# One-hots of the three mean layers: one VectorE instruction for four tiles, in eight places by parity

## The chip, the cores and the metric

The kernel runs on one core of one Trainium2 chip. The metric is the time of one execution in device microseconds; lower is better. Five engines work beside each other: TensorE (PE in the profile, its weight loads PEld), VectorE (DVE), ScalarE (ACT), GpSimd (POOL) and SyncE (SP). GpSimd issues the indirect DMAs that gather rows from HBM.

## The reference

The program is a graph network on 3125 nodes with 256 features and 50,000 edges that are sorted by destination. What the change touches is its first part, three layers of mean aggregation:

```
def _sage_conv(x, src, dst, Wl, bl, Wr, num_nodes):
    msg = x[src]
    agg = segment_sum(msg, dst, num_segments=num_nodes)
    deg = segment_sum(ones, dst, num_segments=num_nodes)
    mean = agg / maximum(deg, 1.0)[:, None]
    return einsum('nd,od->no', mean, Wl) + bl + einsum('nd,od->no', x, Wr)
h = relu(_sage_conv(xn, ...W1...)); h = relu(_sage_conv(h, ...W2...)); h = _sage_conv(h, ...W3...)
x = x + h + mix(xn)
```

The rest (a linear attention beside these layers, a feed-forward of chosen tokens, a graph attention layer, a second mixing layer and a mixture of experts) is the same in both kernels. Destinations are drawn as 3125·u², so early blocks of nodes receive many edges and late ones few.

## The kernel before

Nodes are cut into 25 blocks of 125 (`NB`, `P`). Edges are cut into tiles of 128 and groups of four tiles (`U` = 4). The first two blocks (`ND` = 2) are summed with a dense matrix of counts. The other 23 are summed from gathered rows, in each of the three layers `L`:

- **GpSimd** (lines 599 to 620) gathers a group with four indirect DMAs, one for each tile of 128 edges, into a ring of five groups (`AS`). It reads the row numbers from `idxc` in SBUF, into which a small copy (L599) moves them. It waits for `s_free`, that PE has left the group's place. It issues whole rounds of five groups: 75 groups a layer.
- **SyncE** (L480) turns the landing of a group's four DMAs into `s_landed`, for which PE waits.
- **VectorE**, `one_hots(b, q)` (L869 to L873), makes for each tile a matrix of 128 edges by 125 nodes in bf16, which is 1 where the edge's destination is the node: `tensor_scalar` adds the block's offset `boff` to `iota` and compares with the destination `dstf`. There are four places, one for each tile of a group. Each instruction waits on `s_summed`: the tile of the group before that used its place, or the one behind that, must have been multiplied.
- **TensorE**, `add(b, q, first)` (L1593 to L1605), multiplies each tile's one-hot with the gathered rows, three matmuls a tile (rows are kept as three bf16 parts), into the block's sum.

One call of `one_hots` and one of `add` is a *visit* here: one group for one block. A group whose edges cross from one block into the next is visited for both. There are 93 visits a layer, 279 in all. Late blocks have three visits, the first ones up to eight.

Each engine has its own program and runs the same loop over blocks (`layer`, `body`), with no scheduler. The order in a block `b` is:

- VectorE: the one-hots of the first visit; `mean(b - 1)` (sum over count); in layers 0 and 1 `split(b - 2)` and `follow(b - 2)`; the one-hots of the other visits, in a loop; in layer 2 `follow(b - 2)` here, a chain of twelve instructions (L836 to L939) that normalises the rows and adds them.
- TensorE: `add` of the first visit; transposes of the block before; in layer 2 a transpose and a small product for the router; `add` of the other visits, in a loop; a matmul with zeros that closes the sum (L1654); the products of the block before with the weights (L1666 to L1694).

Before a layer's gathers begin, GpSimd waits until the table of the layer before is stored in HBM, and until its own last gathers have landed.

In a later part, the graph attention layer (L1121 to L1155), VectorE makes its one-hots with `tensor_tensor` (L1148) from a moved row `iotab` (L1155), while GpSimd gathers with the same kind of DMA (L641). Before the layers, VectorE makes one-hots of four tiles with one `tensor_tensor` (L777) when it builds the counts.

Of the kernel before, what the change touches and what calls it, by code (L numbers as in the profile page):

```python
# [8 lines left out]
BF16 = mybir.dt.bfloat16  # L9
ALU = mybir.AluOpType  # L10
# [31 lines left out]
def build(nc, I, out):  # L42
# [12 lines left out]
    with ExitStack() as ctx:  # L55
# [176 lines left out]
        srcf = flat[:, 5192:5192 + NG * U]  # L232
        stages = [t.bitcast(BF16).rearrange("p (r k d) -> p r k d", r=5, k=3) for t in (wB[0:P, 0:1920], wB[0:P, 1920:3840], bigk[0:P, 3125:5045], bigv[0:P, 0:1920], bigq[0:P, 0:1920])]
        rests = bigk[0:P, 5045:5045 + 5 * D].rearrange("p (r d) -> p r d", r=5)
        ohb = oh[:, :, :].rearrange("p u n -> p (u n)")[:, 0:U * P // 2].bitcast(BF16).rearrange("p (u n) -> p u n", u=U)
        counts = [bigk[0:P, k * N:k * N + N] for k in range(ND)]
        adjr = wB[0:P, 0:NB * P].rearrange("p (c n) -> p c n", c=NB)
        adjs = bigq[0:P, 0:NB * P].rearrange("p (c n) -> p c n", c=NB)
# [142 lines left out]
        def relative_range(eng, b):  # L381

            return [eng.value_load(qrel[0:1, k, ds(b, 1)], min_val=0, max_val=NB * NG) for k in range(2)]
# [15 lines left out]
        def sums_of(L, b):  # L399

            return PS[0:P, ds((L * NB + b) % 2, 1), 0:D + 1].rearrange("p a n -> p (a n)")
# [243 lines left out]
        def _(dve):  # L645
# [197 lines left out]
            for L in LAYERS:  # L843
# [10 lines left out]
                if L == 2:  # L854
# [11 lines left out]
                    for c in range(KC):  # L866
                        dve.tensor_copy(Mx[:, c, :], B[4 + c][:, 0:D]).then_inc(s_ctx_w, 1)

                def one_hots(b, q):  # L869
                    for u in range(U):  # L870

                        dve.wait_ge(s_summed[L], (q + (b - ND)) * (U - 1) + max(u, 1))
                        dve.tensor_scalar(ohb[:, u, :], iota[:, :], boff[:, ds(b, 1)], dstf[:, ds((q + base) % NG * U + u, 1)], ALU.add, ALU.is_equal).then_inc(s_onehot[L], 1)  # L873

                def mean(b):

# [78 lines left out]
                def body(b, sums, rows_, after, later):  # L955
                    gathered = sums and not (isinstance(b, int) and b < ND)
                    if gathered:
                        q0, q1 = relative_range(dve, b)
                        one_hots(b, q0)
                    if rows_:  # L960
                        mean(b - 1)
                        if L == 1:

                            dve.wait_ge(s_context, b)
                            dve.tensor_tensor(ek[:, :], blk(k_all, b - 1), kmb[:, :], ALU.subtract).then_inc(s_k_shifted, 1)
                    if after and L < 2:
                        split(b - 2)
                        follow(b - 2)
                    if gathered:
                        with dve.If(q1 > q0 + 1):  # L970
                            with dve.Fori(q0 + 1, q1) as q:
                                one_hots(b, q)
                    if after and L == 0:
                        follow_q(b - 2)
                    if after and L == 2:
                        follow(b - 2)
# [158 lines left out]
            def edges(b, q, nb, nq):  # L1135
                n = q + b
                if nb is not None:
                    masks(nb, nq)
                w = wh[:, ds(n % 2 * U, U), :]
                dve.wait_ge(s_edge_w, n * 4 + 3)  # L1140
                dve.tensor_tensor(w[:, :, 0:D].rearrange("p u (h f) -> p u h f", h=4), G[:, ds(q % AHEAD * U, U), 0:D].rearrange("p u (h f) -> p u h f", h=4),  # L1141
                                  w[:, :, D:GW].rearrange("p u (h f) -> p u h f", f=1).broadcast_to((128, U, 4, 64)), ALU.mult).then_inc(s_edge_w, 1)

                dve.wait_ge(s_block_iota, b + 1)
                for u in range(0, U, 2):

                    dve.wait_ge(s_summed[3], n * U + u + 2)
                    dve.tensor_tensor(oh[:, u:u + 2, :], iotab[:, ds(b % 2, 1), :].broadcast_to((128, 2, P)),  # L1148
                                      dstf[:, ds(q % NG * U + u, 2)].rearrange("p (u n) -> p u n", n=1).broadcast_to((128, 2, P)), ALU.is_equal).then_inc(s_onehot[3], 1)
                if nb is not None:  # L1150
                    weights(nb, nq)
# [356 lines left out]
        def _(pe):  # L1508
# [55 lines left out]
            pe.wait_ge(s_bias_parts, 29)  # L1564
            pe.wait_ge(s_consts, 21)
            for L in LAYERS:
                pe.sem_inc(s_summed[L], U - 1)
                if L:
                    pe.sem_inc(s_free[L], AS)
                if L == 0:  # L1570
# [21 lines left out]
                def add(b, q, first):  # L1592
                    pe.wait_ge(s_landed[L], q + 1)  # L1593
                    for u in range(U):
                        pe.wait_ge(s_onehot[L], (q + (b - ND)) * U + (u + 1))
                        S = sums_of(L, b)
                        row = lambda lo, hi: Gs[:, ring(q, u), lo:hi].rearrange("p a d -> p (a d)")
                        pe.matmul(S, ohb[:, u, :], row(2 * D, 3 * D + 1), start=first and u == 0, stop=False, skip_group_check=True)  # L1598
                        for k in range(2):
                            m = pe.matmul(S[:, 0:D], ohb[:, u, :], row(k * D, k * D + D), start=False, stop=False, skip_group_check=True)  # L1600
                        if u:
                            m.then_inc(s_summed[L], 1)
                        elif not first:

                            m.then_inc(s_free[L], 1)  # L1605
# [339 lines left out]
```

## Time and profile before

| | us |
|---|---|
| runs shown, median of 3 | 2945.57 (2943.97 to 2949.18) |
| profiled execution: its own time | 2949.82 |
| profiled execution: span of the trace | 2948.1 |
| DVE busy in the span | 1646.5 (56%) |
| PE busy | 2269.8 (77%) |
| POOL busy | 1395.2 (47%) |
| one-hots of the mean layers, L873, 1116 instructions | 339.5 busy |

The shares are means over the whole program. The mean layers' gathers run from 258.5 to 1580.5 us of the span; layer 1's begin at 696 and layer 2's at 1101. In the groups of the page, "busy" is the union of the instructions' spans, "mean ns" is the mean of one, and "idle before" is idle time of the same engine that ended with that instruction, with what ended it.

### The profile page before, as it was taken

Reading aid. Unit: us, or ns where it says so; the run is one execution under the profiler, and the core shown is the slowest. Engines: PE = TensorE matmul, PEld = TensorE weight load, DVE = VectorE, ACT = ScalarE, POOL = GpSimd, SP = SyncE. Lnnn points to the kernel's source line nnn. Section 1 sums busy time; section 2 is a strip of 40 time slices with the busy share of each in tenths; the row PEclk is TensorE's granted clock in tenths of the full one; section 3 lists DMA queues with packets and bytes.
Section 4 is the critical chain, followed back from the end, with each engine's and each line's share of the span. In section 5 each row is a group of like instructions: output and inputs, shape, how many; then the busy total and the mean of one; then the engine's idle time right before and its main releaser. Section 6 shows DMA issues by size and latency. Waiting matters only on the chain. (4 is left out here: it accounts for less than half of the span.)

```text
span 2948.1 us, 49522 instructions
## 1 busy us (share of the span) xinstructions
PE 2269.8 (77%) x9771; PEld 1564.2 (53%) x9772; DVE 1646.5 (56%) x4332; ACT 412.8 (14%) x1024; POOL 1395.2 (47%) x1470
## 2 busy tenths in 40 slices
PE   5947788998678887777778996776666676765897
PEld 3625556666566665556555663444444444444444
DVE  6786345663344543455556906733566666665455
ACT  0010011121011110111112323321000000001222
POOL 0031577774777776765552002414777665440000
PEclk9978889999788999898898998987887777665888
DMA  1022555554555556554343001003555433230000
GB/s 51 0 79 89 163 162 164 169 170 147 161 164 167 171 165 188 160 144 120 109 114 73 0 18 34 22 9 78 130 128 128 115 99 94 80 78 5 13 16 16
DMA packets 144598, 294.14 MB, mean 100 GB/s; under 512 B 40880, under 2 KB 84804, under 8 KB 144310
## 3 DMA queue, kind: packets, MB, share of 16 engines
q0 software_dynamic: 76416, 230.02, 28.6%
q1 hardware_dynamic: 52572, 44.32, 4.9%
q10 hardware_dynamic: 15572, 19.38, 2.1%
q8 instruction: 14, 0.23, 0.0%
q14 instruction: 24, 0.20, 0.0%
HBM read 269.47 MB, written 24.16 MB: 100 GB/s over the span
## 5 line engine op out<-in xcount | busy, mean ns | idle before, releaser
L620 POOL DMA_INDIRECT ring<-tab,idxc x900 | 865.2, 961 | 351.2 <-issue 317.7
L873 DVE TENSOR_SCALAR oh<-iota,boff,dstf 128x125 bf16<-128x125 f32 x1116 | 339.5, 362 | 427.5 <-PE PS L1600 371.4
L641 POOL DMA_INDIRECT ring<-gtab,idx x392 | 408.4, 1042 | 288.2 <-issue 116.1
L1598 PE MATMUL PS<-ring,oh 128*125 x1116 | 366.6, 328 | 202.8 <-DVE oh L873 107.0
L1600 PE MATMUL PS<-ring,oh 128*125 x2232 | 487.9, 307 | 0.0
L1847 PE MATMUL PS<-bigq,oh 128*125 x976 | 365.4, 538 | 99.9 <-DVE oh L1148 99.8
L1598 PEld LDWEIGHTS PS<-ring,oh 128*125 128x125 bf16 x1116 | 161.5, 145 | 326.0 <-issue 258.2
L1847 PEld LDWEIGHTS PS<-bigq,oh 128*125 128x125 f32 x976 | 244.6, 263 | 162.2 <-issue 111.0
L1600 PEld LDWEIGHTS PS<-ring,oh 128*125 128x125 bf16 x2232 | 313.2, 146 | 11.3 <-issue 6.9
L1532 PE MATMUL PS<-ring 128*125 128x512 bf16 (+1 forms) x812 | 172.6, 365 | 61.8 <-DVE ring L782 60.5
L629 POOL TENSOR_TENSOR bigv<-bigv 125x512 f32<-125x512 f32 x25 | 35.6, 1424 | 293.6 <-DVE bigv L1052 293.6
L1532 PEld LDWEIGHTS PS<-ring 128*125 x812 | 104.0, 140 | 130.6 <-issue 81.8
L1141 DVE TENSOR_TENSOR bigq<-ring,bigq x122 | 149.8, 1228 | 24.7 <-issue 24.6
L782 DVE TENSOR_SCALAR ring<-ring 128x3126 bf16<-128x3126 f16 x116 | 126.5, 1094 | 37.0 <-PE PS L1532 36.9
L1121 DVE TENSOR_SCALAR bigq<-bigq,dcol (+1 forms) x122 | 45.7, 375 | 104.3 <-SPq L546 53.8
L1666 PE MATMUL PS<-wA,rT 128*125 128x256 f32 x300 | 97.0, 451 | 3.0 <-ACT rT L1322 2.9
L1835 PE MATMUL PS<-tabh,bigq 125*128 (+1 forms) x488 | 63.2, 187 | 44.1 <-DVE bigq L1121 42.6
L1835 PEld LDWEIGHTS PS<-tabh,bigq 125*128 (+1 forms) x488 | 42.6, 104 | 97.5 <-issue 73.3
L1669 PE MATMUL PS<-wA,rT 128*125 128x256 f32 x300 | 93.0, 436 | 0.0
L1357 ACT ACTIVATE bigx<-PS 125x256 f32 (+1 forms) x50 | 19.2, 384 | 521.6 <-PE PS L1669 521.6
L1148 DVE TENSOR_TENSOR oh<-iotab,dstf 128x250 f32 (+1 forms) x244 | 91.5, 412 | 0.6 <-PE PS L1847 0.2
L1469 ACT ACTIVATE mv<-lst 125x1 f32 (+1 forms) x25 | 5.1, 203 | 617.0 <-DVE lst L1199 558.4
(399 smaller groups left out, 3219.9 us busy)
## 6 DMA issues: line engine op xcount, KB each, us to landing
ring<-tab,idxc POOLq DMA_INDIRECT x900
bigq<-drow SPq DMA_DIRECT2D x98, 125.0 KB
tab<-scratch ACTq DMA_DIRECT2D x50, 187.5 KB
wB<-adj SPq DMA_DIRECT2D x25, 305.2 KB
ring<-gtab,idx POOLq DMA_INDIRECT x392
scratch<-in_x_dram ACTq DMA_DIRECT2D x25, 125.0 KB
gtab<-bigv SPq DMA_DIRECT2D x25, 125.0 KB
st<-gtab ACTq DMA_DIRECT2D x25, 125.0 KB
```

The lines of the kernel that those rows point to most:

```text
L620: pool.indirect_dma_start(out=Gs[:, t, 0:3 * D], out_offset=None, in_=tab[L][:, :], in_offset=bass.IndirectOffsetOnAxis(ap=idxc[:, t:t + 1 ...
L641: pool.indirect_dma_start(out=G[:, t % SLOTS, :], out_offset=None, in_=gtab[:, :], in_offset=bass.IndirectOffsetOnAxis(ap=idx[:, t:t + 1], ...
L782: dve.tensor_scalar(ohS[u % 2], siota, srcf[:, ds(q % NG * U + u, 1)], None, ALU.is_equal).then_inc(s_src_onehot, 1)
L873: dve.tensor_scalar(ohb[:, u, :], iota[:, :], boff[:, ds(b, 1)], dstf[:, ds((q + base) % NG * U + u, 1)], ALU.add, ALU.is_equal).then_inc( ...
L1141: dve.tensor_tensor(w[:, :, 0:D].rearrange("p u (h f) -> p u h f", h=4), G[:, ds(q % AHEAD * U, U), 0:D].rearrange("p u (h f) -> p u h f", ...
L1532: m = pe.matmul(B[k][0:P, 0:n], ohD[:, ds((q + b) % 2 * U + u, 1), :].rearrange("p a n -> p (a n)"), ohS[u % 2][:, 512 * k:512 * k + n], s ...
L1598: pe.matmul(S, ohb[:, u, :], row(2 * D, 3 * D + 1), start=first and u == 0, stop=False, skip_group_check=True)
L1600: m = pe.matmul(S[:, 0:D], ohb[:, u, :], row(k * D, k * D + D), start=False, stop=False, skip_group_check=True)
L1666: pe.matmul(O, rT[:, 0, c * P:c * P + P], WrT[:, L, c, :], start=(c == 0), stop=False)
L1669: m = pe.matmul(O, rT[:, 1, c * P:c * P + P], WlT[:, L, c, :], start=False, stop=(c == KC - 1))
L1835: m = pe.matmul(PS[:, ds(4 + n % 2, 1), 24 * u:24 * u + 24].rearrange("p a h -> p (a h)"), ohT[:, ds(n % 2, 1), u * ET:u * ET + ET].rearra ...
L1847: pe.matmul(S, oh[:, u, :], wh[:, ds(n % 2 * U + u, 1), :].rearrange("p a d -> p (a d)"), start=False, stop=False, skip_group_check=True). ...
```

## The change

One instruction a visit makes all four one-hots. `block_iota(b)` first writes the row of node numbers of the block, `iota + boff[b]`, into one of two rows of `iotab`, once a block. `one_hots` then compares that row with the four columns of destinations of the group in one `tensor_tensor`, 128 x 500 elements, f32 in and bf16 out. There are eight places in `oh` (the buffer was twice as large as used), four for even and four for odd visits. VectorE waits until the visit two before has been multiplied, and PE starts `s_summed` with one group more. PE addresses the one-hot by the visit's parity, which it computes in a register. `s_block_iota` is shared with the attention layer, which now counts from 69.

```diff
-        ohb = oh[:, :, :].rearrange("p u n -> p (u n)")[:, 0:U * P // 2].bitcast(BF16).rearrange("p (u n) -> p u n", u=U)
+        ohb = oh[:, :, :].rearrange("p u n -> p (u n)").bitcast(BF16).rearrange("p (u n) -> p u n", u=2 * U)
...
+                def block_iota(b):
+                    dve.tensor_scalar(iotab[:, ds(b % 2, 1), :].rearrange("p a n -> p (a n)"), iota[:, :], boff[:, ds(b, 1)], None, ALU.add).then_inc(s_block_iota, 1)
+
                 def one_hots(b, q):
-                    for u in range(U):
-
-                        dve.wait_ge(s_summed[L], (q + (b - ND)) * (U - 1) + max(u, 1))
-                        dve.tensor_scalar(ohb[:, u, :], iota[:, :], boff[:, ds(b, 1)], dstf[:, ds((q + base) % NG * U + u, 1)], ALU.add, ALU.is_equal).then_inc(s_onehot[L], 1)
+                    n = q + (b - ND)
+                    dve.wait_ge(s_block_iota, L * (NB - ND) + (b - ND) + 1)
+                    dve.wait_ge(s_summed[L], n * (U - 1) + (U - 1))
+                    dve.tensor_tensor(ohb[:, ds(n % 2 * U, U), :], iotab[:, ds(b % 2, 1), :].broadcast_to((128, U, P)),
+                                      dstf[:, ds((q + base) % NG * U, U)].rearrange("p (u n) -> p u n", n=1).broadcast_to((128, U, P)), ALU.is_equal).then_inc(s_onehot[L], U)
...
                         q0, q1 = relative_range(dve, b)
+                        block_iota(b)
                         one_hots(b, q0)
...
-                dve.wait_ge(s_block_iota, b + 1)
+                dve.wait_ge(s_block_iota, b + (3 * (NB - ND) + 1))
...
-                pe.sem_inc(s_summed[L], U - 1)
+                pe.sem_inc(s_summed[L], 2 * (U - 1))
...
+                        one = ohb[:, ds((q + (b - ND)) % 2 * U + u, 1), :].rearrange("p a n -> p (a n)")
                         row = lambda lo, hi: Gs[:, ring(q, u), lo:hi].rearrange("p a d -> p (a d)")
-                        pe.matmul(S, ohb[:, u, :], row(2 * D, 3 * D + 1), start=first and u == 0, stop=False, skip_group_check=True)
+                        pe.matmul(S, one, row(2 * D, 3 * D + 1), start=first and u == 0, stop=False, skip_group_check=True)
                         for k in range(2):
-                            m = pe.matmul(S[:, 0:D], ohb[:, u, :], row(k * D, k * D + D), start=False, stop=False, skip_group_check=True)
+                            m = pe.matmul(S[:, 0:D], one, row(k * D, k * D + D), start=False, stop=False, skip_group_check=True)
```

The order of VectorE in the loop over blocks of layer 2, from the two loads of the block's range to the start of `mean`, before (REGISTER_ALU and ISA rows are register work of the engine's sequencer):

```order
L383 TENSOR_LOAD qrel
L383 ISA x2
L872 ISA
L873 ISA
L873 TENSOR_SCALAR oh<-iota,boff,dstf 128x125
L873 ISA
L873 TENSOR_SCALAR oh<-iota,boff,dstf 128x125
```

and the same place now:

```order
L383 TENSOR_LOAD qrel
L383 ISA x2
L870 ISA
L870 TENSOR_SCALAR iotab<-iota,boff 128x125
L874 REGISTER_ALU
L875 ISA
L876 ISA x2
L876 TENSOR_TENSOR oh<-iotab,dstf 128x500
```

Of four TENSOR_SCALAR (two are shown) one TENSOR_TENSOR is left, behind one new TENSOR_SCALAR a block. In the loop over a block's other visits the four are replaced in the same way, without the new one.

TensorE, one tile in the loop over a block's visits (L1651), before:

```order
L1595 REGISTER_ALU
L1598 ISA
L1598 MATMUL PS<-ring,oh 125x257
L1600 ISA
L1600 MATMUL PS<-ring,oh 125x256
L1600 ISA
L1600 MATMUL PS<-ring,oh 125x256
```

and now:

```order
L1600 REGISTER_ALU
L1604 ISA x2
L1604 MATMUL PS<-ring,oh 125x257
L1606 ISA
L1606 MATMUL PS<-ring,oh 125x256
L1606 ISA
L1606 MATMUL PS<-ring,oh 125x256
```

Each tile has one more register instruction ahead of its first matmul; the matmuls are the same.

## Rows read from the trace of the kernel before

**Rows 1.** The page's costliest groups: gathers of the mean layers, one-hots, gathers of the attention layer

```profile
L620 POOL DMA_INDIRECT ring<-tab,idxc x900 | 865.2, 961 | 351.2 <-issue 317.7
L873 DVE TENSOR_SCALAR oh<-iota,boff,dstf 128x125 bf16<-128x125 f32 x1116 | 339.5, 362 | 427.5 <-PE PS L1600 371.4
L641 POOL DMA_INDIRECT ring<-gtab,idx x392 | 408.4, 1042 | 288.2 <-issue 116.1
```

**Rows 2.** Windows of line 620: stretch, its us, POOL busy (count), PEclk, DMA, GB/s

```profile
722.00:1097.00 375.00, 281.11 (x292) 0.89 0.59 168
...
1277.00:1574.00 297.00, 156.06 (x164) 0.87 0.40 115
```

**Rows 3.** Timeline of POOL, end of layer 1: start us, us, instruction, idle before

```profile
1094.53 0.95 POOL L620 DMA_INDIRECT ring<-tab,idxc  x1 [0.30 <-issue]
1095.79 0.95 POOL L620 DMA_INDIRECT ring<-tab,idxc  x1 [0.31 <-issue]
1100.05 0.19 POOL L599 COPY idxc<-idx 128x12 int32 x1 [3.32 <-issue]
```

**Rows 4.** Timeline of POOL, end of layer 0

```profile
665.38 0.94 POOL L620 DMA_INDIRECT ring<-tab,idxc  x1 [1.38 <-PE PS L1600]
...
677.19 0.95 POOL L620 DMA_INDIRECT ring<-tab,idxc  x1 [2.02 <-PE PS L1600]
...
695.17 0.19 POOL L599 COPY idxc<-idx 128x12 int32 x1 [8.04 <-DMA tab<-scratch]
```

**Rows 5.** Timeline of PE, one block of three visits in layer 2, to the next block

```profile
1496.30 0.47 PE L1598 MATMUL PS<-ring,oh 128*125 x1 [2.83 <-DVE oh L873]
...
1502.16 0.32 PE L1598 MATMUL PS<-ring,oh 128*125 x1
...
1504.70 0.32 PE L1598 MATMUL PS<-ring,oh 128*125 x1 [0.45 <-DVE oh L873]
...
1506.71 0.32 PE L1654 MATMUL PS<-zrow 1*125 1x257 bf16 x1
...
1513.13 0.47 PE L1598 MATMUL PS<-ring,oh 128*125 x1 [2.82 <-DVE oh L873]
```

**Rows 6.** Timeline of DVE, the same block: last one-hots, follow's first and last, next block

```profile
1503.46 1.33 DVE L873 TENSOR_SCALAR oh<-iota,boff,dstf 128x125 bf16<-128x125 f32 x4 [3.84 <-PE PS L1600]
1504.86 0.43 DVE L836 BATCH_NORM_STATS2 lst<-PS 125x6 f32 x1
...
1510.12 0.42 DVE L939 TENSOR_TENSOR bigx<-scratch 125x256 f32 x1
1512.40 1.21 DVE L873 TENSOR_SCALAR oh<-iota,boff,dstf 128x125 bf16<-128x125 f32 x4 [1.86 <-issue]
```

**Rows 7.** Timeline of PE, first matmul of a block of five visits, and of the next

```profile
1273.49 0.32 PE L1598 MATMUL PS<-ring,oh 128*125 x1 [2.76 <-DVE oh L873]
...
1295.26 0.47 PE L1598 MATMUL PS<-ring,oh 128*125 x1 [2.82 <-DVE oh L873]
```

**Rows 8.** Timeline of PE, first matmul of a block of four visits, and of the next

```profile
1351.01 0.47 PE L1598 MATMUL PS<-ring,oh 128*125 x1 [3.75 <-DVE oh L873]
...
1370.55 0.47 PE L1598 MATMUL PS<-ring,oh 128*125 x1 [2.84 <-DVE oh L873]
```

**Rows 9.** Lines 777 and 1155: count, duration ns min/median/max, first and last start, forms

```profile
L777 DVE TENSOR_TENSOR ring<-iotab,dstf x29: 668/670/3092, 34.5 to 246.6; 128x500 f32 x29
L1155 DVE TENSOR_SCALAR iotab<-iota,boff x25: 284/286/476, 2027.3 to 2681.6; 128x125 f32 x21, 128x125 f32<-128x125 f32 x4
```

**Rows 10.** Timeline of DVE and POOL in layer 0: a gather that starts under a TENSOR_TENSOR

```profile
576.21 0.42 DVE L894 TENSOR_TENSOR scratch<-bigx,scratch 125x256 f32<-125x256 bf16 x1 [0.94 <-ACT scratch L1361]
576.29 1.16 POOL L620 DMA_INDIRECT ring<-tab,idxc  x1 [0.30 <-issue]
```

**Rows 11.** Timeline of DVE and POOL in layer 0: a gather under TENSOR_SCALAR one-hots

```profile
592.62 1.28 DVE L873 TENSOR_SCALAR oh<-iota,boff,dstf 128x125 bf16<-128x125 f32 x4 [0.75 <-PE PS L1600]
...
593.24 0.97 POOL L620 DMA_INDIRECT ring<-tab,idxc  x1 [0.16 <-POOL idxc L599]
```

**Rows 12.** Line 1598, register instructions of PE's sequencer: ns min/median/max

```profile
L1598 PEldq FUSED_REGOPS  x1182: 64/69/135, 313.5 to 1573.6; - x197
```

## The prediction

> **What bounds the kernel now.** I began with the costliest groups of the page. The gathers of the mean layers keep GpSimd busy for 865 us and the one-hots keep VectorE busy for 340 us, but VectorE sat idle for 428 us just before its one-hots, mostly waiting for PE [rows 1]. So VectorE has room, and what its one-hots cost is a question of order, stage by stage.
>
> The windows of the gathers split the layers. In layer 1 GpSimd issues 292 gathers in 375 us, 1.28 us each; in the second half of layer 2 only 164 in 297 us, 1.81 us each [rows 2]. The timeline of GpSimd says why: a gather takes 0.95 us and the next begins 0.30 us later, so 1.26 us is its pace, and a group of four takes 5.05 us [rows 3]. Layer 1 runs at that pace to its end, and the first copy of layer 2 follows the last gather by 3.3 us: **layer 1 is bound by GpSimd**. So is layer 0, up to two stalls of 1.1 and 1.7 us over the usual 0.3 at its end, where GpSimd waited for PE to leave a place; the next layer then began on a late store of the table, not on a gather [rows 4].
>
> **The second half of layer 2 is bound by a loop between PE and VectorE.** Its last ten blocks have three visits each. One lasts from 1496.30 to 1513.13, 16.8 us, and PE is idle for 2.83 us before its first visit and 0.45 us before its third, both for one-hots [rows 5]. VectorE shows the loop: the last one-hots of the block wait 3.84 us for a place, until PE is well into the second visit; only then comes follow (1504.86 to 1510.54), then 1.86 us of loop and loads, then the next block's one-hots [rows 6]. The places hold VectorE back, and VectorE then holds PE back.
>
> **The change part by part.** The profiled execution took 2949.8 us, 4 us over the median shown; the sum is made against it.
>
> *The instruction.* Four one-hots take 1.2 to 1.3 us [rows 6]. The new one has the very form that L777 has, 128 x 500 in f32, at 0.67 us [rows 9]. Where GpSimd binds, this saving is hidden behind the gathers and worth nothing. The new row of numbers costs 0.29 us a block [rows 9], 69 times, but lies on the way only where the block's first one-hots do.
>
> *The places, layer 2, blocks of three visits.* The last one-hots now wait for the end of the block's first visit and no longer for the second. That visit ends by 1499, since the first of its four tiles starts at 1496.30 and the transposes follow; VectorE is then through with follow by about 1505 and with the next one-hots, at 1.9 + 0.3 + 0.7 us, by about 1508. PE finishes this block's products at about 1510.3 (2.82 us before 1513.13) [rows 5, 6]. So both waits of PE go, 3.3 us, and PE itself becomes the bound. Against that, each tile has one more register instruction on PE's sequencer. Such a one takes 69 ns [rows 12]; four tiles of the third visit take 2.01 us, 0.50 each, from 1504.70 to 1506.71 [rows 5], and a tile holds four of them, so one more costs between nothing and 0.12 us. I take 0.1, as the engine's own part of the matmuls is shorter at this clock: 0.8 us for the two visits in the loop. And PE's idle time had its price: its first matmul after the wait takes 0.47 us against 0.32 later [rows 5], the lower of its two clock levels (1.2 and 2.4 GHz); without the wait I give back 0.7 us. Net 3.2 us a block (2.4 to 4.0), **ten blocks: 32 us**.
>
> *Blocks of four visits.* The last one-hots wait for the end of the second visit instead of the second tile of the third, and are shorter. In the rows above the second and third visit stand for this block's third and fourth: the visit before ends at about 1502.2, and 0.15 + 0.67 us later, at 1503.0, the one-hots are ready, where 1504.79 was the end [rows 5, 6]: 1.8 us earlier. The next block's first tile is ready 0.6 us later than with one TENSOR_SCALAR (0.29 + 0.67 against 0.35). That leaves 1.2 us, and up to 1.5 us more where PE's shorter wait keeps its clock up. I take 2.0 of a block's 19.5 us [rows 8], **seven blocks: 14 us**.
>
> *Blocks of five visits.* They need four new groups, 20.2 us at GpSimd's pace [rows 3], of 21.8 us now [rows 7]. I count nothing for the three of them.
>
> *The gathers.* This term speaks against the change. A gather that starts 0.08 us after a TENSOR_TENSOR took 1.16 us: it ended 0.82 us after the TENSOR_TENSOR did [rows 10]. A gather wholly under TENSOR_SCALAR one-hots took 0.97 us [rows 11], its usual time behind a copy. The attention layer, whose one-hots and products are TENSOR_TENSOR, has gathers of 1042 ns in the mean against 961 [rows 1]. I read this as a read of the row numbers at a gather's start that a running TENSOR_TENSOR with two inputs in SBUF holds up until it ends. The new instruction is one, for 0.67 us. A stall is its end, less the gather's start, less 0.13 us: at most 0.51 us. With no fixed phase a start falls into that window in 0.51 / 1.26 = 40% of visits, at 0.25 us in the mean, 0.10 us a visit. The ends are 0 and 0.51; I take 0.10, as both engines' steps drift against each other.
>
> The Trainium skill, SBUF — State Buffer, section Who interferes with whom, says that a Vector instruction with two SBUF inputs contends only with a GpSimd instruction that reads SBUF, and that a probe saw `tensor_tensor` not stall a DMA, by inference because descriptors need the write interface. By that probe the term would be nothing and the sum 11 us better; by the row it is not. These gathers take their row numbers from SBUF, which the same section would let contend.
>
> *Layer 1:* 93 visits at 0.10: **+9 us**, all on the path.
> *Layer 0:* GpSimd's stalls of 2.8 us go, its gathers lose 9; it would be ready about 2 us later than now. PE, which lags behind the gathers at the layer's end [rows 4], loses 0.8 us a block to registers and gains one wait of 0.45; over some ten blocks that is 4 us. I take the larger, **+4 us**.
> *First 20 visits of layer 2:* **+2 us**.
>
> *What costs nothing:* the wait for the row of numbers (VectorE's own instruction just before), the larger start of `s_summed`, the shared `s_block_iota` in the attention layer, which counts from another constant.
>
> Sum: -32 - 14 + 9 + 4 + 2 = **-31 us**. From 2949.8 that is 2919, and by the median 2945.6 it is 2915.
>
> **The rivals.**
> *Fast:* the gathers are not held up, and the added register work hides behind matmuls. Then layers 0 and 1 cost nothing and each three-visit block gains 4.0: -40 - 14 = -54, 2892. For it: the gathers' mean of 961 ns is near the 0.95 us of an undisturbed one [rows 1, 3], though other TENSOR_TENSOR of 0.42 us run in these layers. Against it: the gather of 1.16 us [rows 10]. The Trainium skill, SBUF — State Buffer, section Who interferes with whom, has the probe named above on its side.
> *Half:* follow waits for something that I don't see (a result of PE or ScalarE from the block before), so that all 20 blocks gain only the 1.2 us of a four-visit block: -24 + 15 = -9, 2937. For it: follow has two round trips to ScalarE and reads PE's products. Against it: in the rows follow begins at once after the one-hots [rows 6].
> *Slower:* one mechanism, the gathers of layers 0 and 1. Where PE waits for a landing, the new instruction starts a fixed time behind a gather, so its phase may lock inside the window. At s us a visit the loss is 93 s in layer 1, about 93 s - 8 in layer 0 and 20 s in layer 2, against 46 us won: it turns slower from s = 0.26. At 0.35 it costs 33 + 25 + 7, and with a gain cut to 40 the result is +25: 2971. For it: hits in the attention layer pile up to 80 ns over all its gathers [rows 1]. Against it: a stall shifts the phase itself.
> That the change doesn't do what it says I rule out: the order of VectorE has one TENSOR_TENSOR a visit.
>
> **How the numbers follow.** About 0.2%, 6 us, is what a measurement of this kernel can tell from no change. Chances: forecast 0.55, fast 0.2, half 0.12, slower 0.13. The forecast's own ends are about 15 us to either side: 2.4 to 4.0 us a three-visit block gives 8, the rest is the gathers. The range takes in the half rival and the fast one to a little beyond its time, and leaves out the slower one: 2888 to 2946. Faster: 0.54 of the forecast, 0.2 of fast and 0.06 of half, 0.80. Within 0.2%: 0.07, from half and the edge of the forecast. Slower: 0.13.
>
> **What would show it.** In the profile after: DVE's one-hots at some 279 x 0.67 = 187 us busy; GpSimd's gathers in layers 0 and 1 with a mean duration above 961 ns, by some 25, and many of 1.0 to 1.45 us; layer 2's three-visit blocks at 13 to 14.4 us and PE without waits of 2.8 us for one-hots; tiles in PE's loop about 0.6 us apart. Layer 1 about 9 us longer from its first gather to layer 2's. I am wrong on the gain if PE still waits 2 us or more for one-hots in the last ten blocks, and on the loss if gathers under the new instruction stay at 0.95 us.

## The result and the profile after

The changed kernel takes 2965.66 us in the median of 5 runs (2963.5 to 2973.33), the kernel before 2945.57 beside it: a ratio of 1.0071 [1.0057, 1.0085], **20 us slower**. The forecast was 31 us faster.

I cut both profiled executions at the first gather of each layer (L620) and at the last matmul that closes a block's sum. Layer 0 takes 469.6 us where it took 437.9, layer 1 419.6 where it took 404.8, layer 2 444.7 where it took 473.1. **+31.7, +14.8 and -28.4**: layer 2 gained as meant, and layers 0 and 1 lost more than that. (The spans of these two executions differ by 14.4 us, 2962.5 against 2948.1: behind the three layers the program was some 4 us shorter in this one.)

The page's costliest groups, after; they answer to [rows 1], with the line of PE before put first:

```profile
L1598 PE MATMUL PS<-ring,oh 128*125 x1116 | 366.6, 328 | 202.8 <-DVE oh L873 107.0
```
```profile
L620 POOL DMA_INDIRECT ring<-tab,idxc x900 | 883.9, 982 | 340.0 <-issue 283.9
L1604 PE MATMUL PS<-ring,oh 128*125 x1116 | 362.3, 325 | 194.6 <-issue 78.9
L876 DVE TENSOR_TENSOR oh<-iotab,dstf (+1 forms) x279 | 190.3, 682 | 321.8 <-PE PS L1606 274.6
```

VectorE's one-hots fell from 340 to 190 us busy, and the mean gather rose from 961 to 982 ns: both as forecast. PE's idle time ahead of a tile is about as long as before. But its largest part, which was put down to VectorE, is now put down to "issue", time in which PE waited for nothing that the profile shows. The instructions of the first matmul's line, after, show what it issues:

```profile
L1604 PEldq FUSED_REGOPS  x2298: 46/79/153, 313.5 to 1591.5; - x192
```

There were 1182 of 69 ns [rows 12]; 1116 more are one for each tile.

GpSimd's timeline, after, at the ends of layers 0 and 1 [rows 3, 4]:

```profile
694.09 1.16 POOL L620 DMA_INDIRECT ring<-tab,idxc  x1 [3.27 <-PE PS L1606]
...
707.61 1.01 POOL L620 DMA_INDIRECT ring<-tab,idxc  x1 [3.52 <-PE PS L1606]
...
726.57 0.19 POOL L599 COPY idxc<-idx 128x12 int32 x1 [8.92 <-DMA tab<-scratch]
```
```profile
1137.84 0.95 POOL L620 DMA_INDIRECT ring<-tab,idxc  x1 [0.31 <-issue]
1146.22 0.19 POOL L599 COPY idxc<-idx 128x12 int32 x1 [7.43 <-DMA tab<-scratch]
```

GpSimd now waits 3.27 and 3.52 us for PE to leave a place, where it waited 1.38 and 2.02. At the end of layer 1 the table's last store lies 7.4 us behind the last gather, where it was 3.3. PE sets the pace of both layers' late blocks.

**A late block of layer 0.** A block of three visits; PE's timeline before, from the transposes behind the first visit, over the second (652.38) and the third (654.91), to the close of the sum:

```profile
651.71 0.59 PE L1609 MATMUL PS<-ident,st 125*128 125x125 f32 x4
652.38 0.32 PE L1598 MATMUL PS<-ring,oh 128*125 x1
...
652.90 0.32 PE L1598 MATMUL PS<-ring,oh 128*125 x1
...
654.91 0.32 PE L1598 MATMUL PS<-ring,oh 128*125 x1 [0.46 <-DVE oh L873]
...
655.41 0.32 PE L1598 MATMUL PS<-ring,oh 128*125 x1
...
656.94 0.32 PE L1654 MATMUL PS<-zrow 1*125 1x257 bf16 x1
```

The same block after:

```profile
678.00 0.59 PE L1615 MATMUL PS<-ident,st 125*128 125x125 f32 x4
...
679.37 0.32 PE L1604 MATMUL PS<-ring,oh 128*125 x1 [0.78 <-DVE oh L876]
...
680.01 0.32 PE L1604 MATMUL PS<-ring,oh 128*125 x1
...
682.54 0.32 PE L1604 MATMUL PS<-ring,oh 128*125 x1 [0.74 <-issue]
...
683.16 0.32 PE L1604 MATMUL PS<-ring,oh 128*125 x1
...
684.94 0.31 PE L1660 MATMUL PS<-zrow 1*125 1x257 bf16 x1
```

From the transposes' start to the second visit it is 1.37 us instead of 0.67, from the second to the third visit 3.17 instead of 2.53, from there to the close 2.40 instead of 2.03: 1.71 us, and the block takes 13.36 instead of 11.65. Two groups of gathers take 10.1 us at the pace of [rows 3], so PE bound this block before too, and all of it counts. The wait of 0.46 us for VectorE before the third visit has not gone: 0.74 us of PE's own issuing stand in its place. VectorE's timeline before, the one-hots of the second and of the third visit, says why:

```profile
651.81 1.11 DVE L873 TENSOR_SCALAR oh<-iota,boff,dstf 128x125 bf16<-128x125 f32 x4
653.67 1.28 DVE L873 TENSOR_SCALAR oh<-iota,boff,dstf 128x125 bf16<-128x125 f32 x4 [0.75 <-PE PS L1600]
```

PE's first tile needs only the first of the four, which takes 0.36 us [rows 1]. That one was ready at 654.03, 0.88 us before the third visit began: the profile names VectorE, but PE did not wait for it.

**A late block of layer 2**, PE's timeline after [rows 5]:

```profile
1524.29 0.28 PE L1604 MATMUL PS<-ring,oh 128*125 x1
...
1529.68 0.32 PE L1604 MATMUL PS<-ring,oh 128*125 x1 [0.27 <-issue]
...
1532.74 0.47 PE L1604 MATMUL PS<-ring,oh 128*125 x1 [0.28 <-issue]
...
1535.12 0.31 PE L1660 MATMUL PS<-zrow 1*125 1x257 bf16 x1
...
1538.55 0.27 PE L1604 MATMUL PS<-ring,oh 128*125 x1
```

and VectorE's beside it [rows 6]:

```profile
1536.38 0.28 DVE L870 TENSOR_SCALAR iotab<-iota,boff 128x125 f32 x1 [1.66 <-issue]
1537.24 0.68 DVE L876 TENSOR_TENSOR oh<-iotab,dstf  x1 [0.57 <-DVE iotab L870]
...
1541.28 0.68 DVE L876 TENSOR_TENSOR oh<-iotab,dstf  x1 [1.47 <-PE PS L1606]
```

14.26 us where it was 16.83: the wait of 2.8 us for the first one-hots is gone, since VectorE's last one-hots wait 1.47 us for a place and no longer 3.84. In this block the loop is broken as forecast.

### The profile page after: what moved, and what is told of

It is laid out like the page before. It is cut to its first block and busy times, and to the rows that moved or that the text cites. A ratio compares the mean times of both kernels' runs of the same rounds, so it can differ in the third digit from the quotient of the medians.

```text
span 2962.5 us, 49178 instructions
## 1 busy us (share of the span) xinstructions
PE 2286.4 (77%) x9771; PEld 1525.5 (51%) x9772; DVE 1521.1 (51%) x3564; ACT 411.7 (14%) x1024; POOL 1414.8 (48%) x1470
## 3 DMA queue, kind: packets, MB, share of 16 engines
q0 software_dynamic: 76416, 230.02, 28.4%
## 5 line engine op out<-in xcount | busy, mean ns | idle before, releaser
L620 POOL DMA_INDIRECT ring<-tab,idxc x900 | 883.9, 982 | 340.0 <-issue 283.9
L1604 PE MATMUL PS<-ring,oh 128*125 x1116 | 362.3, 325 | 194.6 <-issue 78.9
L1606 PE MATMUL PS<-ring,oh 128*125 x2232 | 479.7, 300 | 0.0
L1853 PE MATMUL PS<-bigq,oh 128*125 x976 | 354.8, 525 | 93.2 <-DVE oh L1153 93.2
L876 DVE TENSOR_TENSOR oh<-iotab,dstf (+1 forms) x279 | 190.3, 682 | 321.8 <-PE PS L1606 274.6
L1604 PEld LDWEIGHTS PS<-ring,oh 128*125 x1116 | 153.8, 138 | 382.9 <-issue 376.9
L1853 PEld LDWEIGHTS PS<-bigq,oh 128*125 128x125 f32 x976 | 238.6, 257 | 153.4 <-issue 104.2
L1606 PEld LDWEIGHTS PS<-ring,oh 128*125 x2232 | 303.1, 140 | 11.6 <-issue 6.7
L1672 PE MATMUL PS<-wA,rT 128*125 128x256 f32 x300 | 91.7, 431 | 3.0 <-ACT rT L1327 2.9
L1675 PE MATMUL PS<-wA,rT 128*125 128x256 f32 x300 | 90.2, 426 | 0.0
```

Source lines behind the costliest of these rows:

```text
L620: pool.indirect_dma_start(out=Gs[:, t, 0:3 * D], out_offset=None, in_=tab[L][:, :], in_offset=bass.IndirectOffsetOnAxis(ap=idxc[:, t:t + 1 ...
L876: dve.tensor_tensor(ohb[:, ds(n % 2 * U, U), :], iotab[:, ds(b % 2, 1), :].broadcast_to((128, U, P)), dstf[:, ds((q + base) % NG * U, U)]. ...
L1604: pe.matmul(S, one, row(2 * D, 3 * D + 1), start=first and u == 0, stop=False, skip_group_check=True)
L1606: m = pe.matmul(S[:, 0:D], one, row(k * D, k * D + D), start=False, stop=False, skip_group_check=True)
L1672: pe.matmul(O, rT[:, 0, c * P:c * P + P], WrT[:, L, c, :], start=(c == 0), stop=False)
L1853: pe.matmul(S, oh[:, u, :], wh[:, ds(n % 2 * U + u, 1), :].rearrange("p a d -> p (a d)"), start=False, stop=False, skip_group_check=True). ...
```

## The experiments

The traces leave two causes for the loss of layers 0 and 1. **Theory PE**: PE's own block became longer, by register work and by the later first one-hot. **Rival GATHER**, which my prediction had as its cost: the TENSOR_TENSORs hold gathers up.

Lengths of the layers as above, from one profiled execution each: layer 1 with the old code in it reads 401.6 to 405.7, so a few us there mean nothing. "Late block" is the median, close to close, of the five three-visit blocks before a layer's last one; then comes the mean gather of layer 0 and layer 1. Ratios below are against the kernel before, run beside.

```
kernel                          median   layer 0/1/2, us         late block 0/1/2    gathers, ns
before                          2945.57  437.9 / 404.8 / 473.1   11.65/10.41/16.87   962 / 962
after                           2965.66  469.6 / 419.6 / 444.7   13.36/12.06/14.26   980 / 980
register only                   3024.72  464.1 / 412.2 / 515.0   13.08/11.78/18.27   960 / 957
eight places, four TS           2947.23  464.1 / 412.4 / 436.0   13.08/11.76/14.21   962 / 956
first tile alone                2954.93  465.2 / 417.5 / 446.2   13.13/11.85/14.28   967 / 968
one wait a visit                2943.60  458.7 / 411.9 / 440.9   12.71/11.48/13.88   992 / 978
four places, one TT             3023.68  464.9 / 416.8 / 515.3   12.89/11.52/17.98   982 / 976
before + idle TENSOR_TENSOR     2963.03  446.6 / 416.2 / 471.2   11.80/10.83/16.93  1000 / 996
before + idle TENSOR_SCALAR     2955.01  440.9 / 410.4 / 475.2   11.65/10.41/16.73   980 / 980
layer 2 only, change            2919.62  437.6 / 401.6 / 446.7   11.65/10.39/14.28   961 / 955
layer 2 only, four TS           2905.28  438.8 / 405.1 / 432.6   11.65/10.44/14.20   963 / 963
the same + two waits            2893.50  436.7 / 402.2 / 421.7   11.59/10.26/13.66   964 / 954
before + two waits              2943.82  437.2 / 405.7 / 469.4   11.58/10.36/17.04   966 / 964
```

**Register only** (ratio 1.0268 [1.0254, 1.0281]). Four TENSOR_SCALARs in eight places, old waits (edit against the kernel before):

```diff
+                        one = ohb[:, ds((q + (b - ND)) % 2 * U + u, 1), :].rearrange("p a n -> p (a n)")
...
+                        dve.wait_ge(s_summed[L], n * (U - 1) + max(u, 1))
+                        dve.tensor_scalar(ohb[:, ds(n % 2 * U + u, 1), :].rearrange("p a n -> p (a n)"), iota[:, :], boff[:, ds(b, 1)], dstf[:, ds((q + base) % NG * U + u, 1)], ALU.add, ALU.is_equal).then_inc(s_onehot[L], 1)
```

> Four TENSOR_SCALARs a visit in eight places by parity, but with the old waits (one visit ahead): only the register work is added. Theory PE: PE's tiles 0.6 us apart instead of 0.5; layer 0 loses 12 to 18 us, layer 1 about 7, layer 2, whose places come free later, up to 10: 2965 to 2980. Rival GATHER: nothing holds a gather, layers 0 and 1 as before, layer 2 at most 10 us longer: 2946 to 2956.

The register work alone, PE's and VectorE's, costs 79 us, more than theory PE said: +26, +7 and +42 us in the three layers, with no TENSOR_TENSOR and with gathers at 957 to 960 ns. GATHER falls as the cause of layer 0's loss: 26 of its 32 us are there without it.

**Eight places, four TENSOR_SCALARs** (ratio 1.0002 [0.9993, 1.0011]). The kernel above with the look-ahead of two visits added:

```diff
-                pe.sem_inc(s_summed[L], U - 1)
+                pe.sem_inc(s_summed[L], 2 * (U - 1))
```

> Eight places by parity and the look-ahead of two visits in all layers, but four TENSOR_SCALARs a visit. Theory PE: the first one-hot is early again, the register work stays: layer 0 loses 12 to 18 us, layer 1 about 7, layer 2 gains 25: about 2942. Rival GATHER: with no TENSOR_TENSOR the gathers are back at a mean of 961 ns, layers 0 and 1 lose nothing, layer 2 gains 25: about 2921.

PE's timeline, the late block of layer 0:

```profile
673.58 0.59 PE L1611 MATMUL PS<-ident,st 125*128 125x125 f32 x4
674.68 0.32 PE L1600 MATMUL PS<-ring,oh 128*125 x1 [0.51 <-DVE oh L874]
...
677.86 0.32 PE L1600 MATMUL PS<-ring,oh 128*125 x1 [0.73 <-issue]
```

and VectorE's, the one-hots of the second visit:

```profile
673.95 1.28 DVE L874 TENSOR_SCALAR oh<-iota,boff,dstf 128x125 f32 x4 [0.27 <-PE PS L1602]
```

Layers 0 and 1 equal those of the kernel above to 0.2 us, layer 2 is 79 us shorter: the places are worth that in layer 2 and nothing elsewhere. Of the 1.71 us of the late block 1.43 remain, so that much is register work. Not all of it is PE's: VectorE's places are addressed by a register too, and its one-hots start 0.37 us after the transposes do (673.95 less 673.58), where it was 0.10 (651.81 less 651.71). By that estimate 0.27 of the 1.43 is VectorE's and 1.16 PE's; no run separates them. Against this kernel the changed one, with one instruction instead of four, loses in every layer: 5.5, 7.2 and 8.7 us.

**One wait a visit** (0.9993 [0.9981, 1.0004]). The changed kernel with one register instruction a tile taken back:

```diff
-                        pe.wait_ge(s_onehot[L], (q + (b - ND)) * U + (u + 1))
+                        if u == 0:
+                            pe.wait_ge(s_onehot[L], (q + (b - ND)) * U + U)
```

> The changed kernel, but PE waits for the one-hots once a visit (they come all at once) and no longer once a tile, which takes back one register instruction a tile. Theory PE: tiles in PE's loop are 0.50 us apart again; of the loss in a layer-0 block (1.7 us) only the 0.7 us before the second visit is left; layer 0 loses 8 to 14 us, layer 1 some 5 to 10, layer 2 gains 35: about 2935. Rival GATHER: the gathers are held up as before, layers 0 and 1 stay within 5 us of the changed kernel: 2955 or more.

PE's timeline, late block of layer 0:

```profile
682.79 0.32 PE L1605 MATMUL PS<-ring,oh 128*125 x1 [0.78 <-DVE oh L876]
...
683.31 0.32 PE L1605 MATMUL PS<-ring,oh 128*125 x1
...
685.58 0.32 PE L1605 MATMUL PS<-ring,oh 128*125 x1 [0.67 <-issue]
```

22 us come back, with layer 0's gathers slower than in the changed kernel (992 ns against 980). The wait for one-hots before the second visit stays; the tiles go from 0.64 apart to 0.52, where 0.50 to 0.52 was before. Theory PE expected 2935; layer 0 still loses 21.

**First tile alone** (1.0031 [1.0021, 1.0041]): TENSOR_SCALAR for a visit's first tile, TENSOR_TENSOR for three.

```diff
-                    dve.tensor_tensor(ohb[:, ds(n % 2 * U, U), :], iotab[:, ds(b % 2, 1), :].broadcast_to((128, U, P)),
...
+                    dve.tensor_scalar(ohb[:, ds(n % 2 * U, 1), :].rearrange("p a n -> p (a n)"), iota[:, :], boff[:, ds(b, 1)], dstf[:, ds((q + base) % NG * U, 1)], ALU.add, ALU.is_equal).then_inc(s_onehot[L], 1)
+                    dve.tensor_tensor(ohb[:, ds(n % 2 * U + 1, U - 1), :], iotab[:, ds(b % 2, 1), :].broadcast_to((128, U - 1, P)),
...
```

> The changed kernel, but a visit's first one-hot is a TENSOR_SCALAR of its own and one TENSOR_TENSOR makes the other three: the register work stays, the first tile is early. It splits the 18 us by which the changed kernel is slower than the one with four TENSOR_SCALARs in eight places (2947). Theory LATENCY (PE waits for the first one-hot at a block's first and second visit): most of them come back, 2946 to 2952. Rival GATHER (gathers held up by the TENSOR_TENSOR, which is still 0.5 us long): 2958 or more, gathers at a mean of 972 ns or more.

Between the two. Of the 18 us that one instruction costs against four, 11 come back, 4.4 of 5.5 in layer 0 but only 2.1 of 7.2 in layer 1; neither expectation had that. In layer 2 the row of numbers, which this kernel keeps, still stands in front of a block's first one-hot.

**Idle TENSOR_TENSOR** (1.0054 [1.0037, 1.0072]): the kernel before, with one more instruction a visit in layers 0 and 1.

```diff
...
+                    if L < 2:
+                        dve.wait_ge(s_block_iota, q + (b - ND + L * 93 + 1))
+                        dve.tensor_tensor(ohb8[:, U:2 * U, :], iotab[:, 0:1, :].broadcast_to((128, U, P)),
+                                          dstf[:, ds((q + base) % NG * U, U)].rearrange("p (u n) -> p u n", n=1).broadcast_to((128, U, P)), ALU.is_equal).then_inc(s_block_iota, 1)
```

> The kernel before, with one TENSOR_TENSOR of 128 x 500 more behind each visit's one-hots in layers 0 and 1, into places that nobody reads: the suspected hold on the gathers alone, with PE's path untouched. Theory GATHER: gathers of layers 0 and 1 at a mean of 975 to 990 ns instead of 962; layer 1, bound by GpSimd, 6 to 10 us longer, layer 0 4 to 9 us: 2956 to 2965. Rival LATENCY: at most 4 us in all, 2946 to 2950.

Timeline of all engines, and GpSimd's gathers in layer 1:

```profile
1077.78 0.67 DVE L879 TENSOR_TENSOR oh<-iotab,dstf 128x500 bf16<-128x500 f32 x1
...
1077.82 1.45 POOL L620 DMA_INDIRECT ring<-tab,idxc  x1 [0.30 <-issue]
```
```profile
L620 POOL DMA_INDIRECT ring<-tab,idxc x300 | 298.8, 996 | 88.5 <-issue 81.2 <-POOL idxc L599 4.3 <-PE PS L1607 2.4
```

The gather ends at 1079.27, 0.82 us after the TENSOR_TENSOR. It is no single case: of the 69 gathers that start with 0.18 us or more of this instruction still to run, 66 end 0.80 to 0.86 us after it. So the hold is real. Layer 0 is 8.7 us longer and layer 1 11.4, about what the gathers took longer (300 of them by 38 and 34 ns), while the late block of layer 0, which PE sets, moves by 0.15. GATHER holds where GpSimd is the bound. VectorE's own longer work goes with it in this run, and nothing here takes the two apart.

**Idle TENSOR_SCALAR** (1.0024 [1.0013, 1.0035]): the same with another instruction.

```diff
-                        dve.tensor_tensor(ohb8[:, U:2 * U, :], iotab[:, 0:1, :].broadcast_to((128, U, P)),
...
+                        dve.tensor_scalar(ohb8[:, U:2 * U, :], iotab[:, 0:1, :].broadcast_to((128, U, P)), boff[:, ds(b, 1)], dstf[:, ds((q + base) % NG * U, 1)], ALU.add, ALU.is_equal).then_inc(s_block_iota, 1)
```

> The control to the idle TENSOR_TENSOR: the kernel before with one idle TENSOR_SCALAR of 128 x 500 behind each visit's one-hots in layers 0 and 1, which takes VectorE about as long but reads one stream of data from SBUF. Theory GATHER (it is the TENSOR_TENSOR's form that holds gathers up): gathers of layers 0 and 1 at 955 to 968 ns as before, layer 1 within 3 us of before: 2944 to 2951. Rival BUSY (VectorE's longer work, not the form, cost the 18 us): gathers near 962 ns all the same, but layers 0 and 1 longer by 8 us each: 2960.

```profile
914.87 0.53 DVE L879 TENSOR_SCALAR oh<-iotab,boff,dstf 128x500 bf16<-128x500 f32 x1
...
914.97 1.26 POOL L620 DMA_INDIRECT ring<-tab,idxc  x1 [0.30 <-issue]
```
```profile
L620 POOL DMA_INDIRECT ring<-tab,idxc x300 | 293.9, 980 | 88.5 <-issue 80.7 <-POOL idxc L599 5.1 <-PE PS L1606 2.1
```

Neither expectation. This gather too ends 0.82 to 0.83 us after VectorE's instruction (916.23 against 915.40), and the mean rises half as far. The same holds for 60 of the 71 gathers that start with 0.18 us or more of it to run. So it is not the two-input form alone that holds a gather.

**Four places, one TENSOR_TENSOR** (1.0263 [1.0243, 1.0282]): the instruction alone, PE's addresses fixed.

```diff
...
-                    dve.tensor_tensor(ohb[:, ds(n % 2 * U, U), :], iotab[:, ds(b % 2, 1), :].broadcast_to((128, U, P)),
+                    dve.tensor_tensor(ohb[:, :, :], iotab[:, ds(b % 2, 1), :].broadcast_to((128, U, P)),
...
-                        one = ohb[:, ds((q + (b - ND)) % 2 * U + u, 1), :].rearrange("p a n -> p (a n)")
+                        one = ohb[:, u, :]
...
-                pe.sem_inc(s_summed[L], 2 * (U - 1))
+                pe.sem_inc(s_summed[L], U - 1)
```

> The one instruction alone: one TENSOR_TENSOR a visit into the old four places, PE without the register. A visit's one-hots can start only when the visit before is multiplied, and PE then waits 0.8 us before each visit. Theory PLACES: 0.8 us at each visit where PE is the bound: layers 0 and 1 lose 15 to 30 us each, layer 2 some 20: 3000 to 3030. Rival INSTRUCTION (a shorter instruction helps where VectorE is in the loop): layer 2 gains 10 or more, all in all under 2960.

78 us slower, as PLACES said. The one instruction needs the eight places, and these need the register.

**Layer 2 only** (0.9909 [0.9895, 0.9923]): the change in that layer, the old `one_hots` in the others.

```diff
...
-                pe.sem_inc(s_summed[L], 2 * (U - 1))
+                pe.sem_inc(s_summed[L], (2 if L == 2 else 1) * (U - 1))
...
-                        one = ohb[:, ds((q + (b - ND)) % 2 * U + u, 1), :].rearrange("p a n -> p (a n)")
+                        one = ohb[:, ds((q + (b - ND)) % 2 * U + u, 1), :].rearrange("p a n -> p (a n)") if L == 2 else ohb[:, u, :]
```

> The change in layer 2 alone; layers 0 and 1 keep four TENSOR_SCALARs in four places. Theory PE (the loss of layers 0 and 1 is PE's own longer block: 0.7 us until four one-hots made at once are there, and register work at 0.1 us a tile) and rival GATHER (it is gathers that TENSOR_TENSORs hold up) both expect layers 0 and 1 as before and layer 2 shorter by the 30 us that the changed kernel showed there: about 2916, clearly under before's 2946. A third, that layer 2 gained only because it began 47 us late (its start finds stores or PE work already done), expects 2935 or more.

Layers 0 and 1 are as before to 3 us, and layer 2 keeps its gain: the three layers are separate accounts.

**Layer 2 only, four TENSOR_SCALARs in eight places** (0.9862 [0.9843, 0.9881]). PE as just above, and `one_hots` of layer 2:

```diff
+                if L == 2:
+                    def one_hots(b, q):
+                        n = q + (b - ND)
+                        for u in range(U):
+                            dve.wait_ge(s_summed[L], n * (U - 1) + max(u, 1))
+                            dve.tensor_scalar(ohb[:, ds(n % 2 * U + u, 1), :].rearrange("p a n -> p (a n)"), iota[:, :], boff[:, ds(b, 1)], dstf[:, ds((q + base) % NG * U + u, 1)], ALU.add, ALU.is_equal).then_inc(s_onehot[L], 1)
```

> Eight places and the look-ahead of two visits with four TENSOR_SCALARs a visit, in layer 2 alone; layers 0 and 1 as before. Theory PLACES (what layer 2 gains comes from the places, not from the one instruction): layer 2's gathers take 442 us instead of 480, as in the kernel with this in all layers: about 2908, which beats the changed layer 2 (2920). Rival INSTRUCTION (part of that gain came from layers 0 and 1 ending later): 2916 or more.

40 us faster than before and 14 faster than the TENSOR_TENSOR in the same place. The gain belongs to the places.

**Two waits** a visit on top of that (0.9821 [0.9807, 0.9834]), and alone (0.9985 [0.9973, 0.9998]):

```diff
-                        pe.wait_ge(s_onehot[L], (q + (b - ND)) * U + (u + 1))
+                        if u < 2:
+                            pe.wait_ge(s_onehot[L], (q + (b - ND)) * U + (1 if u == 0 else U))
```

> Eight places with four TENSOR_SCALARs in layer 2 alone (2905), and in all layers PE waits for one-hots at a visit's first and second tile only, the second time for all four: two register instructions a visit less. Theory PE (PE's register work sets the late blocks): late three-visit blocks of layer 0 fall from 11.65 towards 11 us, layer 1 stays at the gathers' pace, layer 2's fall from 14.2 to 13.8: 2885 to 2897. Rival LATENCY (the second tile now waits for the fourth one-hot, 0.6 us after its own): blocks grow by 0.2 us or more, 2907 or more.

> The kernel before with PE's waits at a visit's first and second tile only, nothing else changed. Theory PE: layer 0 some 8 us shorter, layer 1 at the gathers' pace and within 3 us, layer 2 bound by the loop with VectorE and within 5 us: 2933 to 2940. Rival LATENCY: in layer 2, whose places come free one by one, each visit now waits for its fourth one-hot: 0.3 us or more a visit there, 2950 or more.

PE's timeline of the first of the two, a visit of layer 0:

```profile
664.09 0.32 PE L1608 MATMUL PS<-ring,oh 128*125 x1
...
664.80 0.32 PE L1608 MATMUL PS<-ring,oh 128*125 x1
...
665.22 0.32 PE L1608 MATMUL PS<-ring,oh 128*125 x1
...
665.62 0.31 PE L1608 MATMUL PS<-ring,oh 128*125 x1
```

The second tile waits (0.71 us), the third and fourth come 0.4 us apart: in layers 0 and 1 the two nearly cancel (11.58 against 11.65), so the 8 us expected there did not come. In layer 2, where PE is the bound and the one-hots are ready, a block falls from 14.20 to 13.66. At **2893.5 us** this kernel is 1.8% faster than the one before, and 12 us faster than the same without the edit to the waits.

## Why the prediction was wrong

**The step that failed** is layer 0: "PE ... loses 0.8 us a block to registers and gains one wait of 0.45; over some ten blocks that is 4 us". The runs give 31.7. I had layer 0 bound by GpSimd but for two stalls; PE set the pace of its last fourteen blocks already before (11.65 us against 10.1), so what a block loses there is lost outright. And per three-visit block the loss is 1.71 and not 0.35:
- The registers cost 1.43 (register only: 13.08 against 11.65). I priced eight tiles at 0.1. The tiles inside the visits are near that, with 0.39 and 0.35 us a visit; but the step into the loop and the one from visit to visit cost 0.43 and 0.26 more, for which I had no term, and 0.27 of the 0.43 is VectorE's, whose registers I had not priced.
- The wait of 0.45 was never to be gained. The profile gave it to VectorE, but the one-hot was there 0.88 us before the visit, and with the register work 0.73 us stand there with the old waits as with the new: PE's own issuing ran underneath. My own rows had it: one-hots from 1503.46, the first ready 0.36 us later, and the visit at 1504.70 [rows 5, 6].
- The first tile's latency was missing. Four one-hots made at once are there 0.68 us after the start, one alone after 0.35. I had this in layer 2's four-visit blocks and not in layer 0; it is the 0.28 that the changed kernel loses beyond the register.
- It is not ten blocks: of the last fourteen, ten with three visits lose 16.8 us in all and four with four visits 9.1, and the earlier ones near 6.

**Layer 1, +9 "all on the path", was +14.8.** I read it as bound by GpSimd, from the pace of its gathers and the 3.3 us at its end. That was only just so: its late blocks took PE 10.4 us, two groups of gathers 10.1, and the ring of five groups took up what PE fell behind. With 12.06 a block it no longer could. In the first sixty of its 93 visits, where GpSimd stays the bound, the changed kernel lost 1 to 4 us, hardly more than traces with the same code there differ (3 less to 2 more than before); the gathers' excess of 18 ns over 300 of them is 5.4 us, by estimate, where I had 9. The term on the gathers was right in kind, and its size below my value. Of the 14.8 some 7 are register work (register only) and 2 the first tile's latency (first tile alone); what makes up the rest, the held gathers or VectorE, stays open.

**Layer 2, -44 with its first visits, was -28.** The mechanism held. Three-visit blocks in steady state gain 2.6 us (3.2 forecast, 2.4 the lower end): the 0.45 there turned into issuing as well. But a block behind a longer one still waits for its first one-hots, as PE's timeline shows:

```profile
1463.33 0.32 PE L1604 MATMUL PS<-ring,oh 128*125 x1 [0.67 <-DVE oh L876]
```

Such blocks take 15.1 to 15.6 us, and 14.2 with four TENSOR_SCALARs. I had "the wait for the row of numbers" under what costs nothing, and there it failed: from that row's start to the TENSOR_TENSOR's it is 0.86 us (1536.38 to 1537.24 above), and with 0.68 behind it the first tile is ready 1.2 us later than with one TENSOR_SCALAR, where I had 0.6. Ten three-visit blocks gained 21.5 us (32 forecast), seven four-visit blocks 10.8 (14); the first twenty visits lost 3.9 (2).

**The rivals.** "Slower" had the sign with the wrong mechanism: the gathers' excess in the changed kernel is worth some 5 us a layer at most, against losses of 31.7 and 14.8. What decides is register work, a tenth of a us at each tile and more at each turn of the loop, on an engine that I had not taken for the bound there. "Fast" assumed that this work hides behind matmuls; it does so only in a block's first visit, where PE's sequencer runs ahead under the products of the block before (1.32 us from a block's first matmul to its transposes in layer 0, with and without). "Half" came in part: in the late blocks of layer 2 follow's first trip to ScalarE now makes it wait 1.76 us, where it was 0.36. Before:

```profile
1505.94 0.16 DVE L918 RECIPROCAL lst<-lst 125x1 f32<-125x1 f32 x1 [0.36 <-ACT lst L1350]
```

and after:

```profile
1530.11 0.16 DVE L922 RECIPROCAL lst<-lst 125x1 f32<-125x1 f32 x1 [1.76 <-ACT lst L1355]
```

It did not decide: these blocks still gain 2.6 us.

**What held:** one-hots at 190 us busy (187), the gathers' mean in layers 0 and 1 18 ns higher (25), layer 2's blocks at 14.26 (13 to 14.4), tiles 0.6 us apart.

## What to carry to other kernels

Before an engine is called free, compare the length of its late steps with the pace of the engine that binds: here 10.4 against 10.1 us and 11.65 against 10.1 left no room for one more register instruction a tile. A wait that the profile puts down to another engine may lie on top of the waiting engine's own issuing; taking the wait away then gains nothing. When the awaited instruction ended, against when the waiting one began, tells it beforehand (654.03 against 654.91 here). More places for a buffer pay where two engines wait for each other in a loop; put them there alone, and make the first item early rather than all items cheaply.

## What was not expected of the hardware

- One more register instruction for a matmul operand's address costs about 0.12 us a tile on PE and 0.26 us from one turn of the loop to the next, though such an instruction takes 79 ns in the median; with two waits less a visit the tiles without a wait are 0.4 us apart where it was 0.5.
- A TENSOR_SCALAR of 0.53 us holds up an indirect DMA as a TENSOR_TENSOR of 0.67 does: the gather ends 0.82 us after it. My reading of [rows 10, 11], that only the two-input form does, was wrong. The short ones of 0.36 us mostly do not: in the kernel before, 119 of the 153 gathers that start with 0.18 us or more of one still to run took 0.98 us or less. What sets the two apart, no run here shows. The Trainium skill, SBUF — State Buffer, section Who interferes with whom, does count `tensor_scalar` among the instructions that can contend with GpSimd, by their two-port modes; whether such a mode was on, no run here shows. The probe there that saw no stall of a DMA under `tensor_tensor` does not describe these gathers, where 0.95 us became 1.45; that a Vector instruction with two SBUF inputs contends with a GpSimd instruction that reads SBUF, as the prediction has it from that section, agrees with them.
- PE's lower clock level became rarer with the waits and did not go. Over the late blocks of layer 2 the granted clock was 0.88 before (1383.68 to 1574.26 us) and 0.97 after (1430 to 1592). Matmuls of 0.47 us, which stood behind the wait in the block before [rows 5], stand in the third visit of the one shown after (1532.74). How much of the 0.7 us that I gave back for it came, these runs don't separate.
